# Memory layer: another PE order, the memory updated by ScalarE and Pool, statistics and output products in smaller pieces

### What does this kernel compute?

```python
qkv = (normalised x * ln_g + ln_b) @ w_qkv       # 16 heads of 64
def step(carry, inp):                             # 32 segments, one after the other
    mem, z = carry
    scores = einsum('bhnd,bhmd->bhnm', q_s, k_s) * SCALE     # q, k with rope, causal
    sdpa = einsum('bhnm,bhmd->bhnd', softmax(scores), v_s)
    sq, sk = elu(qn_s) + 1, elu(kn_s) + 1
    num = einsum('bhnk,bhkv->bhnv', sq, mem)
    den = einsum('bhnk,bhk->bhn', sq, z)
    out = beta * num / (den + 1e-6) + (1 - beta) * sdpa
    prev_v = einsum('bhnk,bhkv->bhnv', sk, mem) / einsum('bhnk,bhk->bhn', sk, z)
    mem = mem + einsum('bhnk,bhnv->bhkv', sk, v_s - prev_v)
    z = z + sk.sum(axis=2)
    return (mem, z), out
x = x + outs @ w_out
```

### Which lines change?

DVE no longer adds the update to the memory: ScalarE copies it from PSUM to a new tile `up`, and Pool adds this to the memory. What waited for the memory because of the PSUM bank now waits for the copy. PE's order in a slot is another. The output products of a tile come as 16 pieces of two matmuls in place of 8 of four, the additions to `x` as four in place of two; the statistics of the four batch rows are spread over slots, straight into `g.MV`. In the setup the gate's exponentials and its addition stand behind the normalised rows.

```diff
 # PE, slot k
                     if 0 <= k - 2 < N:
                         score(k - 2)
+                        prev(k - 2)
+                    if 0 <= k < N:
+                        lift_values(k)
                     if 0 <= k - 4 < N:
                         weigh(k - 4)
                     if 0 <= k - 2 < N:
-                        prev(k - 2)
-                    if 0 <= k < N:
-                        lift_values(k)
-                    if 0 <= k - 2 < N:
                         num(k - 2)
+                    if 0 <= k < N:
+                        lift_keys(k)
                     if k + 1 < N:
                         project(k + 1)
-                    for i, n in products.get(k, ()):
-                        product(k, i, n)
+                    for p, b in products.get(k, ()):
+                        product(k, p, b)
                     if 0 <= k - 3 < LEARNED:
                         learn(k - 3)
-                    if 0 <= k < N:
-                        lift_keys(k)
 # weigh on PE (learn likewise waits for up_copied in place of mem_ready)
-                    if LEARNED:
-                        pe.wait_ge(S["mem_ready"], min(j + 1, LEARNED))
+                    pe.wait_ge(S["up_copied"], min(j + 1, LEARNED))
 # ScalarE, ahead of copy_out(k - 4)
+                def copy_update(j):
+                    act.wait_ge(S["upd_ready"], j + 1)
+                    if j:
+                        act.wait_ge(S["mem_ready"], j)
+                    nc.scalar.activation(up[:], b_up, ACT.Copy).then_inc(S["up_copied"], 1)
 # Pool, ahead of spread(k - 3)
+                def remember(j):
+                    pool.wait_ge(S["up_copied"], j + 1)
+                    m = mem[:, j % NQ].rearrange("p b k e -> p b (k e)")
+                    nc.gpsimd.tensor_tensor(m, m, up[:], ALU.add).then_inc(S["mem_ready"], 1)
 # DVE
-                def remember(j):
-                    dve.wait_ge(S["upd_ready"], j + 1)
-                    m = mem[:, j % NQ].rearrange("p b k e -> p b (k e)")
-                    nc.vector.tensor_tensor(m, m, b_up, ALU.add).then_inc(S["mem_ready"], 1)
...
+                def row_stats(i, b):
+                    dve.wait_ge(S["x_ready"], NQ * (i + 1))
+                    nc.vector.bn_stats(raw[:, b, :], g.X[:, i + b * (SEQ // P), :]).then_inc(S["stats"], 1)
+
+                def row_sums(i, b):
+                    dve.wait_ge(S["stats"], BATCH * i + b + 1)
+                    nc.vector.bn_aggr(g.MV[:, i + b * (SEQ // P), :], raw[:, b, :])
...
+                    if k in added_in:
+                        add(k, added_in[k])
+                    if k - 1 in stats_in:
+                        row_sums(*stats_in[k - 1])
+                    if k in stats_in:
+                        row_stats(*stats_in[k])
                     if 0 <= k - 2 < N:
                         recall(k - 2)
-                    if any(n % 4 == 3 for _, n in products.get(k, ())):
-                        add(k)
```

More of the change, by code:

```diff
@@ L1475, in memory_layer @@
     PR, NU, SC = 0, PB * E1, 2 * PB * E1
-    UP, OT, OUT = 4, 192, 384
+    UP, OT = 4, 192
     N = W * NQ
@@ L1507, in memory_layer @@
         oT = s.sb("ot", [P, 2, H // 2, BATCH, 4, SEG])
-        raw, mvb = s.sb("raw", [P, BATCH, 6]), s.sb("mvb", [P, BATCH, 2])
+        up = s.sb("up", [P, BATCH, PB * E1])
+        raw = s.sb("raw", [P, BATCH, 6])
         ps = s.ps("ps", [P, 8, 512])
@@ L1512, in memory_layer @@
         b_ot = ps[:, UP:UP + PB, OT:OT + P]
-        b_out = ps[:, UP:UP + BATCH, OUT:OUT + P]
+        b_out = ps[:, UP + 2:UP + 4, OT:OT + 2 * P].rearrange("p c (d f) -> p c d f", f=P)
         names = ("rows_loaded", "gate_loaded", "loaded", "made", "g_ready", "setup", "xn_ready", "turned", "xt_ready", "proj_ready", "t2_ready", "mates_even", "mates_odd",
@@ L1517, in memory_layer @@
                  "u1_ready", "u_ready", "den_ready", "dn_ready", "m1_ready", "p_ready", "sums_gated", "rsum_ready", "pn_ready", "pt_ready", "pte_ready",
-                 "upd_ready", "mem_ready", "weighed", "ot_copied", "out_ready", "x_ready", "stats")
+                 "upd_ready", "up_copied", "mem_ready", "weighed", "ot_copied", "out_ready", "x_ready", "stats")
         S = {n: s.sem(n) for n in names}
@@ L1540, in values_of @@
             return lift[:, j % NQ, 0].rearrange("p (h d) -> p h d", h=QH)
[L1544 to L1547, removed]
-                if i == W // 4 - 1:
[L1549 to L1556, removed]
+        parts = [(i, PB * q) for i in range(W // 4) for q in range(NQ)]
+        products, added_in, stats_in = {}, {}, {}
+        for p, (i, first) in enumerate(parts):
+            for b in range(BATCH):
+                slot = GROUP * (i + 1) + 4 + (2 * first + b) // (1 if i < W // 4 - 2 else 2)
+                if i == W // 4 - 1:
+                    slot = N + 1 + first // PB
+                products.setdefault(slot, []).append((p, b))
+            added_in[slot + 1] = p
+            if p % NQ == NQ - 1 and i < W // 4 - 1:
+                for b in range(BATCH):
+                    stats_in[slot + 2 + b] = (i, b)
+        adds_by = [sum(at <= k for at in added_in) for k in range(N + 7)]
         def idle(*_):
@@ L1615, in _ @@
                 for k in range(N + 3):
+                    if 0 <= k - 4 < LEARNED:
+                        remember(k - 4)
                     if 0 <= k - 3 < N:
@@ L1624, in _ @@
                 act.wait_ge(S["rows_loaded"], 32)
-                act.wait_ge(S["gate_loaded"], 16)
-                nc.scalar.activation(gate[:, 1, :], gate[:, 0, :], ACT.Exp, scale=-1.0)
-                nc.scalar.activation(gate[:, 2, :], gate[:, 0, :], ACT.Exp).then_inc(S["g_ready"], 1)
                 for c in range(2 * BATCH):
@@ L1632, in _ @@
                                          scale=lncol[:, 0:1], bias=lncol[:, 1:2]).then_inc(S["xt_ready"], 1)
+                act.wait_ge(S["gate_loaded"], 16)
+                nc.scalar.activation(gate[:, 1, :], gate[:, 0, :], ACT.Exp, scale=-1.0)
+                nc.scalar.activation(gate[:, 2, :], gate[:, 0, :], ACT.Exp).then_inc(S["g_ready"], 1)
+                def copy_update(j):
[3 more added lines that the diff above has]
+                    nc.scalar.activation(up[:], b_up, ACT.Copy).then_inc(S["up_copied"], 1)
                 def copy_out(j):
@@ L1637, in copy_out @@
                     if j >= 2 * GROUP and j % GROUP == 0:
-                        act.wait_ge(S["out_ready"], 8 * (j // GROUP - 1))
+                        act.wait_ge(S["out_ready"], 4 * NQ * (j // GROUP - 1))
                     nc.scalar.activation(oT[:, w // 4 % 2, q * PB:q * PB + PB, :, w % 4, :], b_ot.rearrange("p n (b t) -> p n b t", t=SEG), ACT.Copy).then_inc(S["ot_copied"], 1)
@@ L1662, in _ @@
                 for k in range(-1, N + 5):
+                    if 0 <= k - 4 < LEARNED:
+                        copy_update(k - 4)
                     if 0 <= k - 4 < N:
@@ L1692, in weigh @@
                     pe.wait_ge(S["m1_ready"], j + 1)
-                    if LEARNED:
-                        pe.wait_ge(S["mem_ready"], min(j + 1, LEARNED))
+                    pe.wait_ge(S["up_copied"], min(j + 1, LEARNED))
                     if j:
                         pe.wait_ge(S["ot_copied"], j)
-                    if j >= LEARNED:
-                        pe.wait_ge(S["x_ready"], sums_by[j + 4])
                     pe.wait_ge(S["pte_ready"], j + 1)
@@ L1736, in project, with product @@
                     last.then_inc(S["proj_ready"], 1)
[L1738 to L1747, removed]
+                def product(k, p, b):
+                    i, first = parts[p]
+                    pe.wait_ge(S["ot_copied"], GROUP * i + 3 * NQ + first // PB + 1)
+                    pe.wait_ge(S["up_copied"], min(k - 3, LEARNED))
+                    if p:
+                        pe.wait_ge(S["x_ready"], p)
+                    for f in range(first, first + PB):
+                        last = nc.tensor.matmul(b_out[:, b // 2, b % 2, :], oT[:, i % 2, f, b].rearrange("p s t -> p (s t)"), wo[:, f, :], start=(f == first), stop=(f == first + PB - 1))
                     last.then_inc(S["out_ready"], 1)
@@ L1755, in learn @@
                     if j:
-                        pe.wait_ge(S["mem_ready"], j)
+                        pe.wait_ge(S["up_copied"], j)
                         pe.wait_ge(S["ot_copied"], j)
-                    if sums_by[j + 3]:
-                        pe.wait_ge(S["x_ready"], sums_by[j + 3])
+                    if adds_by[j + 3]:
+                        pe.wait_ge(S["x_ready"], adds_by[j + 3])
                     keys = lift[:, j % NQ, 1].rearrange("p (n f) -> p n f", f=P)
@@ L1791, in _ @@
                     if 0 <= k - 2 < N:
-                        prev(k - 2)
+                        num(k - 2)
                     if 0 <= k < N:
-                        lift_values(k)
-                    if 0 <= k - 2 < N:
-                        num(k - 2)
+                        lift_keys(k)
```

(34 more changed lines are left out.)

### What does the profiler show before the change?

The page is one execution under the profiler, slowest core; times in us unless marked ns, Lnnn a source line. Parts: engine busy times, 40 slices in busy tenths (PEclk is TensorE's granted clock), DMA queues, the critical chain, the costliest instruction groups (busy, mean ns, idle before and its releaser), DMA issues. The chain is left out here.

```text
span 3109.3 us, 81234 instructions
## 1 busy us (share of the span) xinstructions
PE 2444.8 (79%) x31568; PEld 1717.5 (55%) x31568; DVE 1776.1 (57%) x5682; ACT 1400.4 (45%) x3528; POOL 809.4 (26%) x808
## 2 busy tenths in 40 slices
PE   2458994759983499899899997858888888888776
PEld 1238882449881134444444444856666666666676
DVE  3462335652334565665665543248988888888532
ACT  1235553335551245444445453535545454444353
POOL 0005651005652000000000000543434343343244
PEclk9959996759995588887898796989999999999888
DMA  3001111001117211011011000121111111111112
GB/s 112 0 28 41 42 40 60 0 30 41 43 39 230 60 26 39 20 39 30 20 49 28 21 2 28 38 79 47 48 44 48 44 44 44 44 47 44 43 33 84
DMA packets 81517, 139.79 MB, mean 45 GB/s; under 512 B 18484, under 2 KB 37597, under 8 KB 78718
## 3 DMA queue, kind: packets, MB, share of 16 engines
q1 hardware_dynamic: 67326, 106.35, 10.9%
q0 software_dynamic: 13824, 28.34, 3.2%
HBM read 69.69 MB, written 35.18 MB: 34 GB/s over the span
## 5 line engine op out<-in xcount | busy, mean ns | idle before, releaser
L1211 ACT ACTIVATE ca_pt<-ca_ps 128x512 f32<-128x512 f32 (+3 forms) x768 | 353.8, 491 | 433.5 <-PE ca_ps L1298 286.6
L568 PE MATMUL ffn_ps<-ffn_xst,ffn_up_w 128*128 128x128 f32 x3456 | 429.4, 278 | 0.2 <-issue 0.2
L568 PEld LDWEIGHTS ffn_ps<-ffn_xst,ffn_up_w 128*128 128x128 f32 x3456 | 411.2, 195 | 1.2 <-issue 1.2
L682 DVE TENSOR_TENSOR ffn_hid<-ffn_sg,ffn_ps 128x512 f32<-128x512 f32 x216 | 148.6, 688 | 330.7 <-PE ffn_ps L568 231.2
L1410 DVE TENSOR_REDUCE ca_m_far<-ca_ps 128x1 f32<-128x128 f32 (+5 forms) x384 | 238.9, 622 | 167.7 <-PE ca_ps L1274 164.0
L409 POOL MEMSET ffn_later<- 128x128 f32 x4 | 0.8, 206 | 1255.0 <-POOLq L42 1255.0
L1274 PE MATMUL ca_ps<-ca_stacks 72*128 72x512 bf16 (+3 forms) x768 | 238.4, 379 | 59.1 <-DMA ca_stacks<-scratch_piece 37.7
L440 POOL DMA_INDIRECT ffn_xs<-ffn_x,ffn_token_at x216 | 209.6, 971 | 253.7 <-DVE ffn_token_at L665 189.1
L1294 PE MATMUL ca_ps<-ca_stacks 75*128 75x512 bf16 (+3 forms) x768 | 266.7, 368 | 6.7 <-ACT ca_pt L1211 3.7
L1606 POOL TENSOR_TENSOR im_pt_e<-im_pt,im_own 128x512 f32<-128x512 f32 x128 | 162.4, 1269 | 415.5 <-DVE im_pt L1864 415.5
L445 POOL DMA_INDIRECT ffn_y<-ffn_ys,ffn_result_at x216 | 211.0, 977 | 227.1 <-DVE ffn_ys L688 195.8
(11 more groups left out here) (313 smaller groups left out, 4690.1 us busy)
## 6 DMA issues: line engine op xcount, KB each, us to landing
im_mates<-im_t SPq DMA_DIRECT2D x256, 128.0 KB, 2.4
ca_stacks<-scratch_piece SPq DMA_DIRECT2D x96, 192.0 KB
ffn_got<-ffn_y SPq DMA_DIRECT2D x48, 256.0 KB, 5.7
ffn_x<-ffn_xn SPq DMA_DIRECT2D x32, 256.0 KB, 2.0
scratch_piece<-ca_piece SPq DMA_DIRECT2D x24, 256.0 KB, 2.9
w_w<-in_L_ffn_experts_w_dram SPq DMA_DIRECT2D x2, 2048.0 KB, 12.2
scratch_toeplitz<-scratch_bias SPq DMA_DIRECT2D x2, 2048.0 KB, 14.3
ffn_xs<-ffn_x,ffn_token_at POOLq DMA_INDIRECT x216
```

What stands on the lines that cost most here:

```text
L568: last = nc.tensor.matmul(ps[:, bank, j * P:j * P + P], up_w[:, n % WS, first + j * P:first + j * P + P], xst[:, n % 2, :], start=True, st ...
L1211: nc.scalar.activation(pt[:, i % 8, lo - c0:hi - c0], ps[:, tile_bank(i), lo - c0:hi - c0], ACT.Exp, scale=SCALE).then_inc(p_ready, 1)
```

### How long did it take before?

| | |
|---|---|
| time, median of 3 | 3098.23 us (3093.7 to 3104.54) |
| profiled execution, time / span | 3111.02 us / 3109.3 us |
| PE busy | 2444.8 us (79%) |
| DVE busy | 1776.1 us (57%) |
| ACT busy | 1400.4 us (45%) |
| POOL busy | 809.4 us (26%) |
| granted clock of PE, mean | 0.865 |

### Did it help?

The edit cost 1.7% of the run time.

The changed kernel takes 3156.74 us (median of 10 runs, 3143.55 to 3171.45), the kernel before 3103.12 us beside it. The ratio is 1.0167, with a 95% interval of 1.0137 to 1.0196.

What follows compares the result with a forecast made beforehand. The prediction took the memory layer's loop over ScalarE's bank copy as the bound: 127 x 6.7 = 851 us against 791 us, +60 us, less 2 us for setup, so 3098 + 58 = 3156 us, range 3128 to 3184.

Steps and rivals of the forecast that it cites:

- a loop over ScalarE's copy: Memory layer's slots: value matmuls wait for ScalarE's late copy of the shared PSUM bank; the new PE order lengthens this cycle.
- 6.70 us: Predicted length of a memory-layer slot after the change, against 6.23 us before: 4.99 + 1.20 + 0.44 us plus handoff.
- 4.99 us: In the kernel before, the time from the values' start to the end of ScalarE's copy of the bank.
- 0.07 us: Estimated handoff from ScalarE's copy back to PE, added once per slot.
- fits beside its two others: Pool's new addition to the memory was claimed to fit in a slot beside Pool's two other additions; no time added.
- whether or not DVE is free: Claim that the memory layer's slot takes 6.7 us regardless of what DVE is doing.
- 851 us: Predicted time of the memory layer's slot loop, 127 x 6.7 us, against 791 us before: +60 us.
- PE's wait for the memory: Weighing matmuls' wait for DVE's addition to the memory, 34.4 us in 79 slots, claimed to go.
- rival forecast of 3043 us: Copy closes no loop and only the wait for the addition disappears, 55 us; chance of faster 0.12.
- Products and statistics: In the memory layer's slots, spreading them should remove waits, products hiding in PE's new wait for the copy; no size given.
- 2 us forecast for the reordered setup: In the setup, the new order was said to perhaps give back 2 us.

### Why was the prediction right?

**The direction and its cause were right: the new PE order closes a loop over ScalarE's copy.** The prediction said that the value matmuls wait for ScalarE's copy of the bank that values and keys share, that ScalarE makes the copy last, behind features and exponentials, and that weighing and key transposes now stand between the values and the projection on which the features wait. That is what the trace shows: values at 2504.20 us, projection, features at 2507.69, copy at 2509.88, the next values at 2510.51 us. The new order put alone into the kernel before makes it 2.2% slower (3164.18 us against 3108.21 us). In the changed kernel, the copy put ahead of features and exponentials gives back 35 us (3121.67 us).

**Its size was off: the loop is 6.31 us, not 6.70 us.** The prediction took 4.99 us from the kernel before and added the whole weighing, 1.20 us, the whole key transposes, 0.44 us, and 0.07 us for the way back to PE. Measured from start to start: values 0.53, weighing 1.20, num 0.39, keys 0.28, projection to features 1.09, features and exponentials 2.19, copy and way back 0.63, together 6.31 us. The weighing was right. The keys cost 0.28 us, because the next matmuls start before the last ones end; values and projection, at 0.63 and 1.20 us before, are 0.10 and 0.11 us shorter in their new places; the way back takes 0.05 us. These four make up the 0.39 us. The 0.07 us was an estimate for which the prediction names no row.

**What the prediction left out made up for it.** It said that Pool's addition "fits beside its two others" and that the loop holds "whether or not DVE is free". Pool has the time, but DVE pays: its scaling of the probabilities (`im_pn`) runs 1104 ns on average in place of 285 ns, because in most slots it starts while Pool adds. With Pool adding only 8 of 520 elements per partition (the values' part of the memory is then left out), it took 301 ns, 117 of 127 slots were 6.3 us and the kernel took 3115.13 us, 42 us less. The stretched DVE passes the loop in the slots that also add products to `x` (6.85 us). There PE waits some 1.7 us for it, and in the next slot its clock may fall. The sum shows the luck in the hit: 127 slots of 6.32 us would be 803 us, 12 us more than before; the measured 844 us contain 41 us of stretched and slowed slots. The prediction's 851 us came from the loop alone, so the step that put Pool's addition, and PE's clock, at nothing failed, and the loop, sized too long, hid that.

**The main cause, then, has two parts.** Of the 53 us that the 128 slots lost, 12 us are the floor that the loop sets and 41 us what lies above it. The loop sets a floor of 6.32 us under every slot, where 44 slots of the kernel before took less than 5.8 us; Pool's addition lifts up to two slots in four above it, first through DVE and then through PE's clock. Counted over the whole loop of the changed kernel, 28 slots near 6.85 us lie above the floor by 15 us together, and 21 slots near 7.7 us, at a granted clock of 0.78 to 0.80, by 29 us; the others, three short ones at the start above all, take 3 us back. Sixteen of the 21 stand right behind one of the 28, but five come before the first of them, so Pool's addition is not shown to be behind those. Without the first hindrance (the copy put ahead) the kernel took 3121.67 us, without the second (Pool's small addition) 3115.13 us, without both 3068.57 us, against 3108.21 us of the kernel before in the same comparison. That PE's wait for the memory (34.4 us in 79 slots) would go was right, and with both hindrances away the kernel does get faster. The rival forecast of 3043 us took this wait, 55 us, for the whole effect; even with both away 40 us were gained, and that in a kernel that leaves out most of the addition.

**Products and statistics** did as forecast: the products hide in PE's wait for the copy, which is still 0.63 to 0.75 us behind them in quiet slots. No run put their spreading back alone, so its own worth stays open, but it need not be small. The kernel before with the new order alone and the changed kernel with Pool's small addition both run at the loop's floor, 6.24 and 6.32 us, and yet are 49 us apart: the first has six slots near 9.4 us, in which additions to `x` and statistics meet, and 25 near 7.75 us at a granted clock of 0.78, the second six of 7.7 us. The two differ in more than the spreading, so this is a hint and no price. The 2 us forecast for the reordered setup came to 0.6 us (26.3 against 26.9 us from the first selection for the mask to the first score).

### What carries over to other kernels?

In a software pipeline, go round each loop of shared buffers and in-order engines before moving work: a piece put between the writer of a buffer and the work that its next release waits for adds its time to that loop, and once the loop is the longest, to every step, however idle the engines look. Price it by start-to-start times, not by the durations of rows. Work handed from DVE to Pool may come back as longer DVE operations: look at which operations of DVE with two inputs in SBUF run while Pool's runs.

### What did the hardware show?

DVE and Pool held each other up. In the changed kernel Pool's addition runs from 2504.71 to 2506.27 us, and DVE's scaling, begun at 2505.04, ends at 2506.42 us:

```profile
2504.71 1.56 POOL L1605 TENSOR_TENSOR im_mem<-im_mem,im_up 128x520 f32<-128x520 f32 x1 [1.63 <-ACT im_up L1647]
...
2505.04 1.38 DVE L1864 TENSOR_TENSOR im_pn<-im_pe_,im_rs 128x128 f32<-128x128 f32 x1
```

It ends 0.15 us after Pool, where alone it takes 0.285 us. From 2300 to 2800 us all 57 that overlap Pool's addition take 1.37 to 1.39 us, the others 0.28 us. Pool pays too: its addition took 1.56 us here, where DVE's `im_el` had begun first, at 2504.46 us, and 1.29 us at 2523.67 us, where Pool began first and DVE's `im_el` then took 1.44 us. The operations that were stretched (`im_pn` and `im_el` beside Pool's addition, `im_uu`, the values less what the memory recalls, beside its rotation of queries and keys) have two inputs in SBUF. DVE operations with one of their inputs in PSUM kept their length beside Pool (`im_u`, the recalled values over their sum, begun at 2500.73 us while Pool ran from 2500.39 to 2501.67 us, took 0.41 us, and 415 ns on average before).

The Trainium skill, page "SBUF — State Buffer", section "Who interferes with whom", says that a DVE instruction with two SBUF inputs contends with a GpSimd instruction that reads SBUF, and that one with at most one SBUF input, outside some modes, does not. Both agree with this trace: 285 to 1104 ns for `im_pn`, and 415 ns unchanged for `im_u`.

PE's clock fell behind a wait. After the 1.73 us for which the scores waited, the windows of the changed kernel give (the stretch, its length, the busy time of PE, PEld, DVE, ACT and POOL with counts, the granted clock, DMA's share and GB/s):

```profile
2517.00:2521.00 4.00, 4.00 (x91) 3.28 (x92) 3.94 (x12) 1.32 (x4) 3.08 (x3) 1.00 0.20 70
2521.00:2523.00 2.00, 0.27 (x40) 0.16 (x23) 1.97 (x4) 2.00 (x11) 0.97 (x1) 1.00 0.00 0
2523.70:2525.00 1.30, 1.30 (x9) 1.11 (x6) 1.30 (x3) 0.00 (x0) 1.26 (x1) 0.74 0.30 107
2525.00:2528.40 3.40, 3.40 (x52) 2.81 (x52) 2.47 (x9) 0.39 (x1) 2.27 (x2) 0.60 0.12 41
2528.40:2531.00 2.60, 1.80 (x102) 1.41 (x100) 1.81 (x6) 2.42 (x11) 0.22 (x1) 1.00 0.03 6
```

PE was busy for 0.27 us of two, and in the slot that follows the granted clock is 0.74 and then 0.60, so most of it lies at the lower level, 1.2 GHz. That slot takes 7.71 us: from start to start weighing, num, keys and projection take 1.93, 0.62, 0.48 and 1.33 us in place of 1.20, 0.39, 0.28 and 1.09, which is the whole 1.40 us above the loop. Not every such wait is followed by it: behind the 6.85 us slot that ends at 2497.95 us comes one of 6.25 us.
